# A recommendation tower on one core: new issue orders on four engines and new PSUM banks

### What is the reference?

```python
e = stack([tbl_f[ids[:, f]] for f in range(39)], axis=1)   # 2048 x 39 x 64
s = sum(e, axis=-1)
z = s[:, _ROW] * s[:, _COL]                                # 741 pairs
h = concatenate([z, dense_ctx], axis=1)                    # 757 columns
h = maximum(h @ W_top1 + b_top1, 0)                        # 512
h = maximum(h @ W_top2 + b_top2, 0)                        # 256
y = h @ W_top3
```

### Which lines change?

The steps are the same before and after, with the same matmuls and copies. New are the order in which TensorE, VectorE, ScalarE and SyncE issue them, the bank that each step uses, and the waits that protect a bank. `X3`, the fourth accumulator, is used for other steps until the first layer starts. `sel`, `factor` and `multiply` take their bank as an argument instead of alternating between S0 and S1. GpSimd's list is not touched.

```diff
-        SEL_BANKS = [S0, S1]
+        X3 = ph[3]
...
             load_ids()
             load_table(0, 0)
+            load_lanes()
...
-            load_lanes()
+            load_dense()
             load_table(1, 0)
             load_table(1, 1)
             load_table(1, 2)
+            load_weights()
             load_table(1, 3)
             load_table(2, 0)
             load_table(2, 1)
             load_table(2, 2)
             load_table(2, 3)
+            load_middle(0, 0)
+            load_weights2()
             load_select()
-            load_weights()
-            load_weights2()
-            store_ids()
-            load_dense()
-            load_middle(0, 0)
...
             load_middle(1, 2)
+            store_ids()
             load_middle(1, 3)
...
-            def multiply(c, k):
+            def multiply(c, k, bank):
...
-            def factor(c, which):
+            def factor(c, which, bank):
...
-            def sel(c, which):
-                at = selects(c, which) - 1
+            def sel(c, which, bank):
...
+            spread(0, 0, G0)
+            spread(0, 1, S1)
+            spread(0, 2, X3)
             table_sum(0, 0)
-            pe.wait_ge(shelf_ready, 1)
-            spread(0, 0, S0)
-            spread(0, 1, S1)
-            table_sum(0, 1)
-            pe.wait_ge(shelf_copied, 1)
-            spread(0, 2, S0)
             pe.wait_ge(shelf_copied, 2)
             spread(0, 3, S1)
+            spread(0, 4, S0)
+            table_sum(0, 1)
+            spread(0, 5, G1)
+            spread(0, 6, G0)
...
-            L1(0, 0, 0)
-            pe.wait_ge(shelf_copied, 32)
-            mid_sum(0, 0, G0)
-            mid_sum(0, 1, G0)
-            mid_sum(0, 2, G0)
-            mid_sum(0, 3, G0)
...
+            mid_sum(0, 0, X3)
...
+            sum_lanes(0, S0)
...
+            mid_sum(0, 1, X3)
...
+            L1(0, 0, 0)
...
+            L1(0, 1, 1)
+            pe.wait_ge(shelf_copied, 39)
+            spread(1, 10, S1)
+            pe.wait_ge(mid_picked_ready, 3)
+            spread(1, 11, G1)
+            L1(0, 1, 2)
+            pe.wait_ge(mid_picked_ready, 4)
+            spread(1, 12, S0)
+            L1(0, 1, 3)
...
-            pe.wait_ge(shelf_copied, 37)
-            spread(1, 9, G0)
-            pe.wait_ge(shelf_copied, 38)
-            spread(1, 10, G1)
-            pe.wait_ge(shelf_copied, 39)
-            spread(1, 11, G0)
```

More of the change, by code:

```diff
@@ L651, in _ @@
[L651 to L656, removed]
+            pick(0, 0, G0)
+            pick(0, 1, X3)
+            slot_copy(0, 4, S0)
+            slot_copy(0, 5, S1)
+            split_w1(0)
+            hot(0, 3)
+            slot_copy(0, 6, S0)
+            hot(0, 4)
+            sum_a(0, 1)
+            split_tables(1)
+            pick(0, 2, X3)
+            pick(0, 3, S1)
             split_w1(1)
@@ L658, in _ @@
             split_w1(2)
[L659 removed]
+            hot(0, 5)
+            hot(0, 6)
             split_w1(3)
+            split_tables(2)
+            pick(0, 4, G0)
+            pick(0, 5, S0)
+            pick(0, 6, G1)
+            split_w1(4)
+            mid_hot(0)
             split_w2()
             sum_a(0, 2)
[L663 to L664 removed]
             split_w1(5)
[L666 to L668 removed]
+            multiply(0, 0, S0)
@@ L745, in _ @@
-            sum_b(1, 0)
+            mid_pick(1, 2, 0, 4, S0, 7)
+            dve.wait_ge(mid_picked_ready, 12)
+            mid_pick(1, 3, 0, 4, S1, 8)
+            hot(2, 0)
+            sum_a(1, 3)
+            split_a(1)
+            hot(2, 1)
+            z_low(1, 2)
             sum_b(1, 1)
[L747 to L750, removed]
             sum_b(1, 2)
-            split_a(1)
             split_mid(4, G0)
@@ L767, in _ @@
+            hot(2, 4)
             z_low(1, 5)
-            pick(2, 0, G1)
+            pick(2, 2, G0)
+            hot(2, 5)
+            pick(2, 3, G1)
+            hot(2, 6)
             mid_hot(2)
[L770 to L779, removed]
+            pick(2, 4, G0)
+            pick(2, 5, S0)
@@ L803, in _ @@
[L803 to L818, removed]
-            z_low(2, 5)
@@ L820, in _ @@
-            dve.wait_ge(mid_picked_ready, 40)
-            mid_pick(3, 1, 0, 5, G0, 14)
+            z_low(2, 1)
+            sum_a(2, 2)
+            dve.wait_ge(mid_picked_ready, 25)
+            mid_pick(2, 2, 0, 5, S0, 11)
+            multiply(2, 2, G0)
+            dve.wait_ge(mid_picked_ready, 30)
+            mid_pick(2, 3, 0, 5, S1, 12)
+            sum_a(2, 3)
+            pick(3, 0, G1)
+            split_a(2)
+            z_low(2, 2)
+            sum_b(2, 2)
+            sum_b(2, 3)
@@ new lines, in _ @@
+            mid_hot(3)
+            split_b(2)
+            multiply(2, 3, G1)
+            multiply(2, 4, G0)
+            hot(3, 1)
+            z_low(2, 3)
+            hot(3, 2)
+            z_low(2, 4)
+            dve.wait_ge(mid_picked_ready, 35)
+            mid_pick(3, 0, 0, 5, S1, 13)
+            multiply(2, 5, G0)
+            hot(3, 3)
+            dve.wait_ge(mid_picked_ready, 40)
+            mid_pick(3, 1, 0, 5, S0, 14)
+            z_low(2, 5)
+            pick(3, 1, S1)
+            pick(3, 2, G1)
@@ L822, in _ @@
+            hot(3, 4)
+            pick(3, 3, G0)
+            hot(3, 5)
+            hot(3, 6)
+            h1_low(2, 0)
+            pick(3, 4, G0)
+            pick(3, 5, S0)
+            pick(3, 6, S1)
+            h1_low(2, 1)
             dve.wait_ge(mid_picked_ready, 45)
             mid_pick(3, 2, 0, 5, G1, 15)
[L824 to L831, removed]
@@ L851, in _ @@
+            multiply(3, 0, S0)
+            h1_low(2, 3)
+            sum_b(3, 0)
+            sum_b(3, 1)
+            z_low(3, 0)
+            sum_a(3, 0)
+            sum_a(3, 1)
+            multiply(3, 1, G1)
+            sum_a(3, 2)
+            sum_a(3, 3)
+            sum_b(3, 2)
             split_a(3)
             sum_b(3, 3)
+            z_low(3, 1)
+            multiply(3, 2, S0)
             split_b(3)
-            multiply(3, 3)
+            z_low(3, 2)
+            multiply(3, 3, G1)
@@ L988, in _ @@
             round_w1(0)
+            shelf_copy(0, 18, G1)
             round_w1(1)
             round_w1(2)
-            slot_copy(1, 1, G0)
-            round_w1(3)
+            shelf_copy(0, 19, S1)
+            shelf_copy(0, 20, G0)
+            shelf_copy(0, 21, G1)
+            shelf_copy(0, 22, S1)
+            shelf_copy(0, 23, S0)
+            round_w1(3)
+            shelf_copy(0, 24, G1)
+            shelf_copy(0, 25, G0)
+            round_w1(4)
+            shelf_copy(0, 26, X3)
+            shelf_copy(0, 27, G1)
@@ L1021, in _ @@
-            shelf_copy(1, 14, G1)
-            late_a(0, G0)
-            shelf_copy(1, 15, G1)
-            shelf_copy(1, 28, G0)
-            factor(0, "FL")
-            late_b(0, G1)
+            slot_copy(1, 3, G0)
+            early_copy(0, S0)
+            slot_copy(1, 4, G1)
+            factor(0, "FE", S1)
+            shelf_copy(1, 1, G0)
+            z_high(0, 0)
+            z_high(0, 1)
+            shelf_copy(1, 2, S0)
+            shelf_copy(1, 3, G0)
+            shelf_copy(1, 4, S1)
@@ L1027, in _ @@
+            shelf_copy(1, 5, G1)
+            shelf_copy(1, 6, G1)
+            z_high(0, 2)
+            slot_copy(1, 5, G0)
+            shelf_copy(1, 7, S0)
+            shelf_copy(1, 8, G0)
+            shelf_copy(1, 9, S1)
+            shelf_copy(1, 10, S1)
+            shelf_copy(1, 11, G1)
+            slot_copy(1, 6, G0)
+            shelf_copy(1, 12, S0)
+            late_a(0, S0)
+            shelf_copy(1, 13, S1)
+            factor(0, "FL", G0)
+            shelf_copy(1, 14, S0)
             z_high(0, 3)
+            shelf_copy(1, 15, S0)
@@ L1102, in spread @@
                 row = c * LANE + f
+                if c == 0 and f == 0:
+                    pe.wait_ge(shelf_ready, 1)
                 pe.matmul(bank[:, :], ident[:, row:row + 1].to_broadcast([P, P]), shelf_h[:, :], start=True,
@@ L1206, in sel @@
                 rhs = s_b[0:d, :] if which == 5 else s[0:d, c % 2, :]
-                pe.matmul(SEL_BANKS[at % 2][0:n, :], bc[0:d, O_SEL + x * P:O_SEL + x * P + n], rhs, start=True,
+                pe.matmul(bank[0:n, :], bc[0:d, O_SEL + x * P:O_SEL + x * P + n], rhs, start=True,
                           stop=True).then_inc(selected, 1)
@@ L1367, in _ @@
-            spread_slots(1,3, G1)
+            spread(0, 12, S0)
+            pe.wait_ge(slot_copied, 1)
+            spread_slots(0, 1, G0)
+            pe.wait_ge(shelf_copied, 11)
+            spread_slots(0, 2, G1)
+            spread(0, 13, X3)
+            table_sum(1, 0)
+            pe.wait_ge(shelf_copied, 12)
+            spread(0, 14, S1)
+            pe.wait_ge(slot_copied, 3)
+            spread(0, 15, G1)
+            look(0, 0, G0)
+            pe.wait_ge(shelf_copied, 14)
+            look(0, 1, X3)
@@ new lines, in _ @@
+            spread(0, 16, S0)
+            pe.wait_ge(shelf_copied, 15)
```

(179 more changed lines are left out.)

693 lines of the change are left out of this document (244 added, 449 removed).

### What does the profiler show before the change?

The page is one execution under the profiler, slowest core; times in us unless marked ns, Lnnn a source line. Parts: engine busy times, 40 slices in busy tenths (PEclk is TensorE's granted clock), DMA queues, the critical chain, the costliest instruction groups (busy, mean ns, idle before and its releaser), DMA issues.

```text
span 195.4 us, 4358 instructions
## 1 busy us (share of the span) xinstructions
PE 171.1 (88%) x1646; PEld 111.9 (57%) x1659; DVE 144.5 (74%) x384; ACT 81.5 (42%) x145; POOL 120.4 (62%) x124
## 2 busy tenths in 40 slices
PE   0666999569998499989997999999989999999993
PEld 0443244113774156656785765588767657777881
DVE  0432447999887999999997789999789992936130
ACT  3252658998203863074321511543241053544223
POOL 5877777878777777777777787787777820000000
PEclk9997569975999969999999999999999999999999
DMA  6999999981699999995999997111899100000000
GB/s 206 419 382 386 321 393 350 404 311 27 192 410 393 388 383 339 339 399 148 327 387 366 222 308 287 27 30 29 167 225 326 31 17 0 4 0 3 0 0 0
DMA packets 13269, 43.70 MB, mean 224 GB/s; under 512 B 3056, under 2 KB 3968, under 8 KB 13120
## 3 DMA queue, kind: packets, MB, share of 16 engines
q1 hardware_dynamic: 9392, 39.42, 56.9%
q0 software_dynamic: 3712, 3.81, 7.2%
q10 hardware_dynamic: 144, 0.19, 0.3%
HBM read 43.14 MB, written 0.27 MB: 222 GB/s over the span
## 4 chain that ended last, share of the span: by engine, by line
PE 63%; DMA 20%; DVE 10%; issue 3%; ACT 3%; another core or an unknown queue 0%; SPq 0%; DVEq 0%
PE ph L1228 10%; DMA mid_hots<-shelf_scratch 8%; PE ph L1232 8%; PE ph L1229 8%; DMA stage<-early 6%; DMA stage<-middle 5%; PE g L1167 4%; PE ph L1121 4%; PE ph L1248 4%; PE ph L1249 4%; PE ph L1252 4%; PE s L1207 3%; PE g L1142 3%; PE g L1121 3%; PE s L1103 3%
## 5 line engine op out<-in xcount | busy, mean ns | idle before, releaser
L430 POOL DMA_INDIRECT rows<-tab,front x68 | 67.9, 998 | 22.1 <-issue 20.4
L440 POOL DMA_INDIRECT rows<-tab,front x48 | 50.0, 1041 | 14.6 <-issue 14.6
L1228 PE MATMUL ph<-z_hi,w_hi 126*128 126x512 f32 (+1 forms) x96 | 41.9, 436 | 0.0
L1232 PE MATMUL ph<-z_lo,w_hi 126*128 126x512 f32 (+1 forms) x96 | 37.7, 393 | 0.0
L1229 PE MATMUL ph<-z_hi,w_lo 126*128 126x512 f32 (+1 forms) x96 | 37.7, 392 | 0.0
L538 DVE TENSOR_SCALAR hots<-hots,front 125x2048 bf16<-125x2048 bf16 x28 | 21.0, 762 | 7.1 <-ACT hots L878 7.1
L565 DVE SCALAR_TENSOR_TENSOR picked<-slot_b,front,g 128x512 bf16<-128x512 bf16 x28 | 20.3, 739 | 5.5 <-PE g L1142 5.5
L935 ACT ACTIVATE h_hi<-ph 128x512 fp32r<-128x512 f32 x16 | 9.6, 598 | 30.2 <-PE ph L1232 29.5
L1228 PEld LDWEIGHTS ph<-z_hi,w_hi 126*128 126x128 f32 (+1 forms) x96 | 18.0, 188 | 7.0 <-issue 3.8
L929 ACT CAST z_hi<-z 126x512 fp32r<-126x512 f32 (+1 forms) x24 | 14.8, 621 | 16.4 <-DVE z L618 16.2
L618 DVE TENSOR_TENSOR z<-factors,s 126x512 f32<-126x512 f32 (+1 forms) x24 | 15.8, 679 | 7.1 <-ACT factors L918 6.0
(11 more groups left out here) (89 smaller groups left out, 239.8 us busy)
## 6 DMA issues: line engine op xcount, KB each, us to landing
stage<-middle SPq DMA_DIRECT2D x17, 800.0 KB, 8.1
hots<-shelf_scratch SPq DMA_DIRECT2D x17, 512.0 KB, 10.6
stage<-early SPq DMA_DIRECT2D x3, 768.0 KB, 5.0
stage<-middle SPq DMA_DIRECT2D x3, 750.0 KB
stage<-early SPq DMA_DIRECT2D x3, 640.0 KB, 6.5
rows<-tab,front POOLq DMA_INDIRECT x116, 5.6
slot_b<-slot_scratch SPq DMA_DIRECT2D x8, 224.0 KB, 11.3
stage<-early SPq DMA_DIRECT2D x3, 512.0 KB, 6.4
```

The costliest lines, as they stand in the source:

```text
L430: pool.indirect_dma_start(rows[:, slot, i, :], None, gathered[i], bass.IndirectOffsetOnAxis(ap=idc[:, n, i:i + 1], axis=0)).then_inc(rows_ ...
L440: pool.indirect_dma_start(rows[:, slot, i, :], None, gathered[i], bass.IndirectOffsetOnAxis(ap=idc[:, n, i:i + 1], axis=0)).then_inc(rows_ ...
L1228: pe.matmul(ph[m][:, :], hi, z_hi[0:n, zi, :], start=(k == 0), stop=False)
L1232: mm = pe.matmul(ph[m][:, :], hi, z_lo[0:n, zi, :], start=False, stop=(k == KCH - 1))
```

### How long did it take before?

| what | before |
|---|---|
| three runs, us | 198.9, 201.43, 201.9 |
| median, us | 201.43 |
| profiled execution: time / span, us | 197.23 / 195.4 |
| mean granted TensorE clock | 0.946 |
| TensorE matmul busy, us | 171.1 (88%) |
| VectorE busy, us | 144.5 (74%) |
| ScalarE busy, us | 81.5 (42%) |
| GpSimd busy, us | 120.4 (62%) |
| moved by DMA | 43.70 MB, mean 224 GB/s |
| chain that ended last | PE 63%, DMA 20%, DVE 10%, issue 3%, ACT 3% |

### What was predicted before the run?

The prediction took TensorE to bound most of the kernel; 2.2 and 2.7 us of idle time plus 1.4 us of clock made 6.3 us, so 201.4 becomes 195.1. It predicted 195 us, between 189.5 and 200.5.

### Did it help?

Faster: a run takes 4.4% less time than it did.

| what | before | after |
|---|---|---|
| runs, us | 198.18, 198.9, 201.43, 201.9 | 188.97, 189.13, 189.56, 191.15 |
| median, us | 200.17 | 189.34 |
| ratio, 95% interval | | 0.9555 [0.9446, 0.9664] |
| profiled execution: time / span, us | 197.23 / 195.4 | 189.13 / 187.3 |
| mean granted TensorE clock | 0.946 | 0.982 |

The account below looks back on a forecast made before the run.

Parts of the forecast that it names:

- TensorE bounds the kernel: TensorE nearly gapless behind the first 74 us; a new order wins only where it stands still or runs at low clock.
- Half of the idle time from 30 to 48 us, 2.2 us: From 30 to 48 us, TensorE's idle time is 2.96 + 1.37 = 4.3 us; half of it, 2.2, is won.
- Clock from 40 to 48 us, 1.4 us: From 40 to 48 us, granted clock 0.59; full clock would save 2.7 us, of which half, 1.4, is taken.
- Three quarters of the idle time from 52 to 74 us, 2.7 us: In 52:64 and 64:74, TensorE idles 2.65 + 0.96 = 3.6 us; three quarters, 2.7, is won.
- the quarter that I held back: The part of TensorE's 3.6 us idle time in 52:64 and 64:74 left uncounted when three quarters, 2.7, were taken.
- No matmul is removed, so nothing is won behind 74 us: Behind 74 us: the same matmuls remain and TensorE is nearly gapless, so no gain there.
- Slower, because the weights ahead of the last tables push the first layer back by 4 us: At the first layer's start: weights loaded earlier delay it some 4 us; slower by over 2% had chance 0.08.
- The time of about 206 us: Slower case: first layer some 4 us late, plus 1 us lost per chunk at one misjudged wait; chance 0.08.
- the first term: From 30 to 48 us: half of TensorE's 4.3 us idle time, 2.2 us, is won.

### Why the prediction had the direction right and the size too small

The kernel went from 200.2 to 189.3 us by the medians of four runs, ratio 0.9555 [0.9446, 0.9664]; the prediction was 195 us, 0.968 of the earlier median of 201.4. Its range began at 189.5: the median lies 0.2 us under that, while 0.9555 of 201.4 us is 192.5, within it. The main cause is that the new order up to the first layer and the new order behind it need each other: each alone is worth about 1%, both 4.5%. In the start the first middle table is summed early, in the idle fourth accumulator, which frees its stages, so the middle tables' loads keep running (the DMA share from 40 to 50 us rose from 0.39 to 0.98). Behind it the spreads, looks and transpose of the second chunk stand between first-layer matmuls, so TensorE no longer waits for ScalarE after each spread (busy from 60 to 70 us: 6.55 of 10 us before, 10.00 after). With only the start of the order new the kernel took 195.73 us, ratio 0.9915 [0.9869, 0.9961]; with only the rest new 197.04 us, ratio 0.9903 [0.9822, 0.9985]. With everything new but the mixing the median was 194.83 us, but the four runs spread from 191.32 to 197.75, so the price of the mixing alone is open; the early sum was not undone alone.

Point by point:

- TensorE bounds the kernel, and only its idle or slowly clocked time can be won: this held. TensorE's idle time plus busy time x (1 - granted clock) is 33.4 us of the profile before and 25.0 after, and what remains of the span is 162.0 and 162.3 us. The span's gain of 8.1 us is all loss that went away.
- Half of the idle time from 30 to 48 us, 2.2 us: missed. From 30 to 48 us it fell by 0.4 us only, from 4.3 to 3.9. In 30 to 40 us it fell from 2.96 to 1.06 us, and it came back in 40 to 50 us, from 1.39 to 3.14 us. The first layer starts at 48.3 us as before (48.2). TensorE waits 2.65 us there for the split of the middle table's sum, which stands on VectorE behind a sum whose gathered rows land at 47.17. The DMA that brought them took 6.66 us after its issue at 40.49; the median gather of this kernel takes 3.5. The Trainium skill, "DMA: Bandwidth & Descriptors", section "Issuing engines are not separate DMA queues", says that DMAs started by the scalar, sync or gpsimd engine share the same 16 DMA engines and interleave; the traces agree. With the middle tables' loads in flight the DMA share from 40.5 to 47 us was 1.01; with the second table's loads held back it was 0.29, and the same sum, whose gather was issued at 39.97, ran at 44.59 us without a wait. So the early loads, which carry the gain further on, delay the first layer's start.
- Whether that idle time would have moved the end is open. With the split put ahead of the gathered sum the first layer began at 47.2 us and the median was 189.11 us against 189.34, but two of the four runs took 186.67 and 187.96 us. With the second middle table's loads held back the first layer began at 45.84 us, and the kernel still took 192.37.
- Clock from 40 to 48 us, 1.4 us: the sign was right and the place too narrow. In that window the clock went from 0.59 (near the lower of the two levels, 1.2 GHz) to 1.00, and all of its cost of 2.7 us went; but 30 to 40 us now ran at 0.83, a new cost of 1.5 us. So idle time and clock together fell by 1.6 us from 30 to 48, where 3.6 were forecast.
- The first 30 us, at which the prediction put nothing: 3.3 us of loss went there, all of it in the first 20, where TensorE was busy 12.6 instead of 9.9 us, and ScalarE, which copies the broadcasts, 12.2 instead of 6.5: the broadcasts now start ahead of the first table. From 20 to 30 us it ran 9.67 us busy at a granted clock of 0.61 before and 5.77 us busy at full clock after; that is 5.9 and 5.8 us of work at full clock, so the better clock there won nothing. How much of the 3.3 us is the order and how much the execution is open: a second kernel with the old start lost 9.7 us in its first 30, less than the 11.7 of the changed kernel, but 19.5 in its first 50, against 18.0.
- Three quarters of the idle time from 52 to 74 us, 2.7 us: right in its mechanism, too small. From 52 to 74 us idle time fell by 3.5 us, from 3.6 to 0.1, with nothing left to the quarter that I held back, and 1.2 us of low clock from 64 to 74 us, which were not in the sum, went too. Idle time and low clock from 50 to 80 us together fell from 5.2 to 1.0 us.
- No matmul is removed, so nothing is won behind 74 us: the count holds, with a loss of 6.0 and 5.9 us behind 80 us. But it hid a condition. Here a lead won by 65 us lasted only while the next middle tables arrived as early. When the loads of the fourth middle table were made to wait until the third one's sum was half split on VectorE, TensorE had no gap up to 72 us, then VectorE waited 2.63 us for the load and TensorE after it, and the kernel took 192.84 us, ratio 0.9698 [0.9600, 0.9796]: about a third of the gain went. A like wait ahead of the second table's loads (for the split of the first) gave 192.37 us, ratio 0.9631 [0.9521, 0.9741], which the interval of the changed kernel overlaps, with TensorE idle 4.45 us behind VectorE's 5.62 us. The Trainium skill, "TensorE: Matmul & The Clock Gate", section "Architectural detail: the array is 16× 32×32, not 1× 128×128", has VectorE's queue as strictly first in, first out; the trace agrees, as VectorE ran no later step of its list in those 2.63 and 5.62 us.
- Slower, because the weights ahead of the last tables push the first layer back by 4 us: did not happen. The small tables' last sum ended some 1.6 us later (31.9 to about 33.5 us), and the first layer began at the same time. The time of about 206 us does not follow from its terms either: 4 us at the start and 1 us in each of four chunks on 201.4 make 209.4.

So the step that failed is the sum: 2.2 + 2.7 + 1.4 = 6.3 us were forecast and 8.5 us of loss went in the profiles. The idle time from 30 to 48 us came to 0.4 instead of 2.2, the idle time from 52 to 74 us to 3.5 instead of 2.7, and the first 30 us, with 3.3 us, were not in it at all. That the total came near is in part luck: what the first term lacked, the stretch that was left out more than made good.

The better clock goes with the new start, and not with one execution: over whole executions the mean granted clock was 0.929 to 0.965 in 37 runs of the two kernels with the old start (mean 0.947) and 0.946 to 1.000 in 30 runs of the six with the new one (mean 0.971). But it wins little by itself, since the ten runs with only the start new had 0.967 on average and took 1% less.

Not tried, and open: what the order of the later chunks is worth by itself; what the early sum of the first middle table is worth by itself; and what the new places of the later shelf and slot loads do. Before, 16.29 us of a load of the middle tables' one-hot shelves for the third chunk, from 99.94 us on, were on the chain that ended last, and VectorE waited 2.4 us for such loads; after, these go out at 95.95 and 96.34 us and nothing waits for them.

### What carries over to other kernels?

Where an engine with a full queue bounds the kernel, count its idle time and its busy time x (1 - granted clock) stage by stage, from the very start of the span: that is all that a reordering of the same steps could win here, as the rest closed to 161 to 163 us of work in eight kernels. Add the two before crediting either: a stretch can trade low clock for idle time and win nothing, as the one from 20 to 30 us did here. A gap closed in the middle was kept here only where the loads of the following stages came forward with it, so follow the ring of stages (load, sum, free, load) as far as the end of the tables. Two halves of a reordering can each be worth 1% and together 4.5%, so a test of one half does not price it.

### What did the runs show of the hardware that was not expected?

- The granted clock of the first 50 us differs much between kernels that issue nearly the same list: the stretch from 20 to 30 us ran at 0.61 (busy 9.67 us) and 1.00 (9.29 us) with the old start, and at 1.00 (5.77 us) and 0.66 (8.04 us) with the new one. At full clock that is 5.9 and 9.3 us of work, then 5.8 and 5.3, so a higher clock in one profile need not mean that more was done.
- Where the clock was low, blocks cost in proportion: 123 sums over a middle table took 2.86 us in the kernel before, at a granted clock of 1.00, and 5.05 us in the one with the old start and the new rest, at 0.55.
- Loads in flight delay a gather: with the middle tables' loads running (DMA share 1.01 to 1.03 from 40.5 to 47 us) VectorE waited 2.5 to 3.0 us for the same gathered rows in four kernels, where the gather took 6.66 us in the changed one. In one kernel with these loads held back (0.29) VectorE did not wait, and the gather had landed within 4.6 us of its issue.
